# Routing arithmetic moved on VectorE, the logit difference moved to ScalarE, slot counts as six products

## The edit

The subtraction `logit_gap` on VectorE goes, and ScalarE computes exp(second - first) for each of the two token tiles from the two logits, with the first as a bias and a scale of -1. The reciprocal is written into `rows` itself, so that the copy of L801 goes. In VectorE's step the one-hot rows, the first sum and the reciprocal move behind scan 2, `gate_o` stays ahead of it, `log_norms` moves to the place right behind scan 3, and `places` (with the copy of the token numbers) moves behind `log_sigmoid` and `second_shift`. `log_norms` reads one of its two inputs from PSUM instead of SBUF, and ScalarE's logarithm is two instructions of half the width. On TensorE the 11 products of `count` become 6 wider ones, placed behind `expand_v` 0 of the next sequence, and `transpose_x` moves behind `expand_v` 1 and waits for `log_norms` instead of the logarithm.

```diff
--- before.py
+++ after.py
@@ -88,7 +88,7 @@
         sq_kv = sb("sq_kv", [P, 2 * T])
         sq_q = sb("sq_q", [P, 2, T])
         qT = sb("qT", [P, 2, T])
-        log_kv = sb("log_kv", [P, 2 * T])
+        log_k = sb("log_k", [P, T])
         log_sum, r_kv = sb("log_sum", [P, T]), sb("r_kv", [P, T])
         kT = sb("kT", [P, 2, T])
 
@@ -110,7 +110,7 @@
         top_i = sb("top_i", [P, TT, 8], u32)
         base = sb("base", [P, TT, TOP_K])
         end = sb("end", [P, TOP_K])
-        gap, e_gap, e_sum, p_one = (sb(n, [P, TT]) for n in ("gap", "e_gap", "e_sum", "p_one"))
+        e_gap, e_sum = (sb(n, [P, TT]) for n in ("e_gap", "e_sum"))
         hot = sb("hot", [P, TT, 3, EXPERTS], bf16)
         hots = sb("hots", [P, 3, EXPERTS], bf16)
         seen = sb("seen", [P, 3, EXPERTS], bf16)
@@ -156,7 +156,7 @@
             "xn_ready xT_ps xnT_ready zg_ps kv_ps q_ps gate ls_ready a_ready sig_ready silu_ready sqkv_ready sqq_ready "
             "q_ready vhi_ready vlo_ready means_ps logkv_ready logsum_ready r_ready k_ready vE_ps kv_done scan_done qs_done red_done "
             "osq_ready den_ps r_o rsilu_ready y_ready x1_ps x1_ready ln2_stats ln2 shift_ready xn2_ready "
-            "x2T_ps x2T_ready lg_ps top hot_ready hots_ready base_ready gap_ready egap pos_ps pos_read route p_chain "
+            "x2T_ps x2T_ready lg_ps top hot_ready hots_ready base_ready egap pos_ps pos_read route p_chain "
             "seen_ready rows_ready slot_ready first_sent0 first_sent1 second_sent0 second_sent1 "
             "xe0 xe1 w1_0 w1_1 w2_0 w2_1 xeT_ps xhi_ready xlo_ready w1hi_ready w1lo_ready h_ps relu_done hsq_done ye_ps y_out spread0 spread1 tagged cleared "
             "mix_in0 mix_in1 mix_in2 mix_in3 pair_sum mixed stored"
@@ -468,7 +468,8 @@
                 act.wait_ge(S["means_ps"], q + 1)
                 if since(q, 1):
                     act.wait_ge(S["logsum_ready"], q)
-                nc.scalar.activation(log_kv[:, :], FA, ACT.Ln, bias=eps_rms[:, 0:1]).then_inc(S["logkv_ready"], 1)
+                nc.scalar.activation(log_k[:, :], FA[:, 0:T], ACT.Ln, bias=eps_rms[:, 0:1]).then_inc(S["logkv_ready"], 1)
+                nc.scalar.activation(FA[:, T:2 * T], FA[:, T:2 * T], ACT.Ln, bias=eps_rms[:, 0:1]).then_inc(S["logkv_ready"], 1)
 
             def norm_kv(q):
 
@@ -519,8 +520,10 @@
                 nc.scalar.copy(xn2T[:, :], TA[:, T:2 * T]).then_inc(S["x2T_ready"], 1)
 
             def exp_gap(q):
-                act.wait_ge(S["gap_ready"], q + 1)
-                nc.scalar.activation(e_gap[:, :], gap[:, :], ACT.Exp).then_inc(S["egap"], 1)
+                act.wait_ge(S["top"], q * 2 + 1)
+                for t in range(TT):
+                    nc.scalar.activation(e_gap[:, t:t + 1], top[:, t, 0:1], ACT.Exp, bias=top[:, t, 1:2],
+                                         scale=-1.0).then_inc(S["egap"], 1)
 
             first_norms(0)
 
@@ -676,10 +679,10 @@
 
             def log_norms(q):
 
-                dve.wait_ge(S["logkv_ready"], q + 1)
+                dve.wait_ge(S["logkv_ready"], (q + 1) * 2)
                 if since(q, 1):
                     dve.wait_ge(S["r_ready"], q)
-                nc.vector.tensor_tensor(log_sum[:, :], log_kv[:, 0:T], log_kv[:, T:2 * T], ALU.add).then_inc(S["logsum_ready"], 1)
+                nc.vector.tensor_tensor(log_sum[:, :], FA[:, T:2 * T], log_k[:, :], ALU.add).then_inc(S["logsum_ready"], 1)
 
             def norm_k(q, b):
 
@@ -759,9 +762,6 @@
                 for t in range(TT):
                     last = nc.vector.max_index(top_i[:, t, :], top[:, t, :], LG[:, t * EXPERTS:(t + 1) * EXPERTS])
                 last.then_inc(S["top"], 1)
-
-            def logit_gap(q):
-                nc.vector.tensor_tensor(gap[:, :], top[:, :, 1], top[:, :, 0], ALU.subtract).then_inc(S["gap_ready"], 1)
 
             def one_hot(q):
 
@@ -784,12 +784,12 @@
 
 
             def sum_of_two(q):
-                dve.wait_ge(S["egap"], q + 1)
+                dve.wait_ge(S["egap"], (q + 1) * TT)
                 nc.vector.tensor_scalar(e_sum[:, :], e_gap[:, :], 1.0, None, ALU.add).then_inc(S["p_chain"], 1)
 
-            def chance(q):
+            def chance(q, b):
                 dve.wait_ge(S["p_chain"], q * 2 + 1)
-                nc.vector.reciprocal(p_one[:, :], e_sum[:, :]).then_inc(S["p_chain"], 1)
+                nc.vector.reciprocal(rows[:, b, :, 0, C], e_sum[:, :]).then_inc(S["p_chain"], 1)
 
 
             def own_place(q, b):
@@ -797,15 +797,15 @@
                 dve.wait_ge(S["pos_ps"], q + 1)
                 nc.vector.tensor_tensor(hot_pos[:, :, :, :], POS.rearrange("p (t k e) -> p t k e", t=TT, k=3),
                                         hot[:, :, :, :], ALU.mult).then_inc(S["pos_read"], 1)
-                dve.wait_ge(S["p_chain"], q * 2 + 2)
-                nc.vector.tensor_copy(rows[:, b, :, 0, C], p_one[:, :]).then_inc(S["rows_ready"], 1)
-                nc.vector.tensor_copy(rows[:, b, :, :, C + 1].bitcast(i32),
-                                      token_ids[:, bass.ds(q * TT, TT), :]).then_inc(S["rows_ready"], 1)
 
             def places(q, b):
                 dve.wait_ge(S["pos_read"], q + 1)
                 nc.vector.tensor_reduce(place[:, :, :], hot_pos[:, :, :, :], AX.X, ALU.add).then_inc(S["route"], 1)
-                nc.vector.tensor_tensor(rows[:, b, :, 1, C], e_gap[:, :], p_one[:, :], ALU.mult).then_inc(S["rows_ready"], 1)
+                nc.vector.tensor_copy(rows[:, b, :, :, C + 1].bitcast(i32),
+                                      token_ids[:, bass.ds(q * TT, TT), :]).then_inc(S["rows_ready"], 1)
+
+                dve.wait_ge(S["p_chain"], q * 2 + 2)
+                nc.vector.tensor_tensor(rows[:, b, :, 1, C], e_gap[:, :], rows[:, b, :, 0, C], ALU.mult).then_inc(S["rows_ready"], 1)
                 dve.wait_ge(S["hots_ready"], q + 1)
                 nc.vector.tensor_tensor(seen[:, :, :], seen[:, :, :], hots[:, :, :], ALU.add).then_inc(S["seen_ready"], 1)
                 dve.wait_ge(S["route"], q * 4 + 1)
@@ -820,13 +820,12 @@
 
                 best(s - 2)
                 best_index(s - 2)
-                logit_gap(s - 2)
                 one_hot(s - 2)
                 add_hot(s - 2)
                 norm_gate(s - 1, o)
                 gate_o(s - 1, o)
                 sum_of_two(s - 2)
-                chance(s - 2)
+                chance(s - 2, b)
                 own_place(s - 2, b)
                 places(s - 2, b)
                 residual(s - 1, o)
@@ -853,24 +852,23 @@
                     best_index(s - 2)
                 if within(s, SEQS):
                     key_value(s, b, 2)
-                if within(s - 2, SEQS):
-                    logit_gap(s - 2)
-                    one_hot(s - 2)
                 if within(s - 1, SEQS):
                     gate_o(s - 1, o)
-                if within(s - 2, SEQS):
-                    sum_of_two(s - 2)
-                    add_hot(s - 2)
                 if within(s, SEQS):
                     scan(s, b, 2)
                 if within(s - 2, SEQS):
-                    chance(s - 2)
+                    one_hot(s - 2)
+                    add_hot(s - 2)
+                    sum_of_two(s - 2)
+                    chance(s - 2, b)
                 if within(s, SEQS):
                     key_value(s, b, 3)
                 if within(s - 1, SEQS):
                     residual(s - 1, o)
                 if within(s, SEQS):
                     scan(s, b, 3)
+                if within(s + 1, SEQS):
+                    log_norms(s + 1)
                 if within(s - 1, SEQS):
                     second_stats(s - 1)
                 if within(s - 2, SEQS):
@@ -878,13 +876,12 @@
                 if within(s - 1, SEQS):
                     second_mean(s - 1)
                 if within(s + 1, SEQS):
-                    log_norms(s + 1)
+                    log_sigmoid(s + 1)
+                if within(s - 1, SEQS):
+                    second_shift(s - 1)
                 if within(s - 2, SEQS):
                     places(s - 2, b)
-                if within(s - 1, SEQS):
-                    second_shift(s - 1)
-                if within(s + 1, SEQS):
-                    log_sigmoid(s + 1)
+                if within(s + 1, SEQS):
                     norm_k(s + 1, o)
                     key_value(s + 1, o, 0)
                     silu_gate(s + 1, o)
@@ -981,7 +978,7 @@
 
                 pe.wait_ge(S["xn_ready"], q * TT + TT)
                 if since(q, 1):
-                    pe.wait_ge(S["logkv_ready"], q)
+                    pe.wait_ge(S["logsum_ready"], q)
                 for t in range(TT):
                     last = nc.tensor.transpose(FA[:, t * P:(t + 1) * P], xn[:, t, :], ident[:, :])
                 last.then_inc(S["xT_ps"], 1)
@@ -1081,16 +1078,17 @@
 
                 pe.wait_ge(S["hot_ready"], q + 1)
                 pe.wait_ge(S["seen_ready"], q + 1)
-                W = 3 * EXPERTS
-                for t in range(TT):
```

(43 more changed lines are left out.)

## What the kernel has to compute

```python
x = x + attn(layernorm(x), Wq, Wk, Wv, Wg, Wgt, Wo)    # S_t = exp(g_t) S_{t-1} + k_t^T v_t; o_t = q_t S_t
xf = layernorm(x).reshape(N, C)                        # N = 2048, C = 128
top_logits, top_idx = jax.lax.top_k(xf @ w_g.T, 2)     # E = 8 experts
router_probs = jax.nn.softmax(top_logits, axis=-1)
oh = jax.nn.one_hot(top_idx, E, dtype=jnp.int32)       # a token's place with its expert: all first
oh_t = oh.transpose(1, 0, 2).reshape(2 * N, E)         # choices are counted ahead of all second ones
pos = jnp.cumsum(oh_t, axis=0).reshape(2, N, E).transpose(1, 0, 2)
rank = jnp.sum((pos - 1) * oh, axis=-1)
valid = rank < capacity                                # capacity = 640
buf = zeros(E, capacity, C).at[top_idx, rank].add(xf * valid)
h = jnp.square(jax.nn.relu(einsum('ecd,edf->ecf', buf, c_fc)))
expert_out = einsum('ecf,efd->ecd', h, c_proj)
x = x + sum_over_choices(expert_out[top_idx, rank] * router_probs * valid)
```

## Baseline

| what | before |
| --- | --- |
| time, median of 3 (lowest to highest) | 241.33 us (241.0 to 241.67) |
| profiled execution, its own time | 239.22 us |
| span of the profiled execution | 237.3 us |
| busy: PE, DVE, ACT, POOL | 185.9, 174.6, 116.1, 125.7 us |
| chain that ended last: PE, DVE, issue, DMA, ACT | 30, 28, 19, 11, 5% |
| chain, share of DVE gap L764 | 3.2% |
| start of L764 in five successive steps | 55.97, 70.21, 84.85, 99.14, 113.03 us |
| one step, mean of the four between them | 14.27 us |

### Its profile

One profiled execution on the slowest core, in us unless ns is written; L12 is line 12 of the kernel. 1 busy time (PEld: TensorE's weight loads), 2 busy tenths in 40 slices (PEclk: granted clock), 3 DMA queues, 4 the chain that ended last, 5 costly groups with the idle time before them and its releaser, 6 DMA issues.

```text
span 237.3 us, 4223 instructions
## 1 busy us (share of the span) xinstructions
PE 185.9 (78%) x1167; PEld 158.8 (67%) x1167; DVE 174.6 (74%) x547; ACT 116.1 (49%) x289; POOL 125.7 (53%) x138
## 2 busy tenths in 40 slices
PE   6779999978798787895952796989998999997000
PEld 5358877756676656674831684989998999997000
DVE  4699899989999999999956403775865865754034
ACT  4668789576575865646053303824624525411000
POOL 8106563558596684957756450063655645666500
PEclk9979999999999999998697589999999999999855
DMA  4999900000000000001001114351633623201086
GB/s 102 295 262 203 327 30 0 0 27 23 1 34 11 22 22 0 34 15 34 11 11 45 38 45 112 100 146 45 188 89 100 191 64 132 80 29 38 29 311 219
DMA packets 24976, 20.58 MB, mean 87 GB/s; under 512 B 2336, under 2 KB 21424, under 8 KB 24960
## 3 DMA queue, kind: packets, MB, share of 16 engines
q1 hardware_dynamic: 22560, 15.89, 24.6%
q0 software_dynamic: 2400, 4.50, 5.6%
HBM read 10.34 MB, written 10.56 MB: 88 GB/s over the span
## 4 chain that ended last, share of the span: by engine, by line
PE 30%; DVE 28%; issue 19%; DMA 11%; ACT 5%; SPq 2%; POOL 1%; DVEq 1%; POOLq 1%; ACTq 0%
PE bank L1174 12%; PE wide L1162 10%; DVE state L708 6%; DMA xe<-slots 6%; DVE wide L697 3%; DVE gap L764 3%; PE bank L1149 2%; DMA xall<-L_attn_x 2%; DMA picked<-chosen 2%; PE bank L1006 2%; PE wide L1057 1%; DVE top_i L760 1%; DVE x L962 1%; DVE x L727 1%; PE bank L1007 1%
## 5 line engine op out<-in xcount | busy, mean ns | idle before, releaser
L367 POOL DMA_INDIRECT chosen<-y,tags x40 | 40.9, 1023 | 42.3 <-DVE y L928 35.5
L312 POOL TENSOR_TENSOR qs<-state,qT 128x512 f32<-128x512 f32 x32 | 40.9, 1277 | 31.8 <-DVE state L708 31.6
L339 POOL DMA_INDIRECT slots<-rows,slot x32 | 31.7, 990 | 16.5 <-issue 13.3
L708 DVE TENSOR_TENSOR_SCAN state<-decay,wide 128x512 f32<-128x512 f32 x32 | 38.7, 1209 | 0.4 <-ACT decay L433 0.2
L1174 PE MATMUL bank<-w,h 128*128 128x128 f32 x320 | 37.1, 276 | 1.7 <-issue 1.7
L1174 PEld LDWEIGHTS bank<-w,h 128*128 128x128 f32 x320 | 36.6, 192 | 1.9 <-issue 1.9
L1044 PE MATMUL wide<-qs,pick 128*128 128x256 f32 x128 | 34.4, 403 | 2.5 <-POOL qs L312 2.3
L911 DVE TENSOR_TENSOR h<-h_relu 128x640 f32<-128x640 f32 x32 | 26.4, 826 | 4.0 <-ACT h_relu L591 3.5
L1044 PEld LDWEIGHTS wide<-qs,pick 128*128 128x128 f32 x128 | 23.0, 196 | 9.2 <-POOL qs L312 5.8
L591 ACT ACTIVATE h_relu<-wide 128x640 f32<-128x640 f32 x32 | 22.1, 706 | 10.6 <-PE wide L1162 8.3
L928 DVE TENSOR_SCALAR y<-bank,tags 128x128 f32<-128x128 f32 x40 | 13.4, 348 | 18.7 <-PE bank L1174 18.7
(11 more groups left out here) (143 smaller groups left out, 385.1 us busy)
## 6 DMA issues: line engine op xcount, KB each, us to landing
slots<-empty_rows SPq DMA_DIRECT2D x8, 325.0 KB, 8.9
xe<-slots SPq DMA_DIRECT2D x8, 325.0 KB, 3.2
w<-L_ffn_c_fc SPq DMA_DIRECT2D x8, 256.0 KB, 3.9
w<-L_ffn_c_proj SPq DMA_DIRECT2D x8, 256.0 KB, 3.7
picked<-chosen SPq DMA_DIRECT2D x4, 512.0 KB, 5.3
chosen<-zero_rows SPq DMA_DIRECT2D x7, 256.0 KB, 6.5
out<-x SPq DMA_DIRECT2D x4, 256.0 KB, 2.4
chosen<-y,tags POOLq DMA_INDIRECT x40, 2.2
```

The lines of the kernel that those rows point to most:

```text
L312: nc.gpsimd.tensor_tensor(qs[:, j % 2, :].rearrange("p (e t) -> p e t", e=2), state[:, j % 2, :].rearrange("p (e t) -> p e t", e=2), qT[:, ...
L339: nc.gpsimd.indirect_dma_start(out=slots, out_offset=bass.IndirectOffsetOnAxis(ap=slot[:, b, t, c:c + 1].bitcast(u32), axis=0), in_=rows[: ...
L367: nc.gpsimd.indirect_dma_start(out=chosen, out_offset=bass.IndirectOffsetOnAxis(ap=tags[:, b, j, 1:2].bitcast(u32), axis=0), in_=y[:, b, j ...
L708: nc.vector.tensor_tensor_scan(state[:, j % 2, :], decay[:, b, :], VE[j % 2], 0.0, ALU.mult, ALU.add).then_inc(S["scan_done"], 1)
```

## Measured

Slower: a run takes 2.4% more time than it did.

| what | before | after |
| --- | --- | --- |
| time, median (lowest to highest), 4 runs each | 241.17 us (239.21 to 241.67) | 246.28 us (245.22 to 247.3) |
| ratio, 95% interval | | 1.024 (1.019 to 1.029) |
| span of the profiled execution | 237.3 us | 245.7 us |
| DVE busy | 174.6 us | 174.8 us |
| last row sent to its slot has landed | 139.47 + 2.29 = 141.76 us | 145.15 + 2.57 = 147.72 us |

The account below looks back on a forecast made before the run. VectorE's list and what holds it were taken to set the attention step of 14.27 us. Savings of 6.0 us over 5.5 steps plus 0.3 us in the tail took 241.3 to 235.0 us, range 230.5 to 239.0 us.

Parts of the forecast that it names:

- The step that failed: VectorE, attention half: remaining small operations stand where Pool sends rows or is done with its product; such operations take 0.16 us elsewhere.
- Removing the two old waits: VectorE: logit subtraction and probability copy sit out Pool products, about a microsecond each; removal gives 0.98 and 0.94 us a step.
- 11.3 us less work on VectorE: VectorE over seven steps: 7.5 + 6.0 - 14 x 0.16 us freed by removing subtraction and copy, not all expected as gain.
- The loop through Pool: Slots release Pool's dispatches, then read_out 0 and the gate product, 6.4 us after the slots; that holds gate_o and scan 2.
- a step shorter by 1.1 us: Attention half: the step of 14.27 us shrinks by about 1.1 us to 13.2 us; over 5.5 steps 6.0 us.
- The price of the order: Ahead of the slots: log_sigmoid adds an estimated 0.6 us and the wait for second_shift an estimated 0.2 us.
- the copy's wait: VectorE, at the slots: the copy waits for a Pool product until 76.99 us; removing it gives 0.94 us in the loop.
- this end: Moved operations meet Pool's products behind scan 2 and in places; with later slots about 243 us; slower by over 0.3%: 0.05.

## Afterwards

### Why the prediction was wrong

Forecast was 235.0 us (230.5 to 239.0), and the kernel took 246.28 us against 241.17 us.

**The main cause** is one instruction. The change moved the addition of the one-hot rows (24 bf16 elements, both inputs in SBUF) on VectorE behind scan 2, the third of a step's four scans. The end of scan 2 is also what releases Pool's third product with q. The addition comes 0.20 us after that end, and waits until the product is over: it takes 1.96 to 1.99 us instead of 0.16 us in five steps, and 1.28 us in the first, where Pool sends no row ahead of the product. With Pool's product held back until VectorE's small operations were done, and nothing else changed, the kernel took 234.59 us, 2.5% less than before (ratio 0.975, 0.971 to 0.979), and a step 13.41 us instead of 15.20 us. In a kernel where a small sum stood in the place of the addition and waited in some steps only, a step with the wait took 15.25 us and one without it 13.40 us, in the same execution.

**The step that failed** was the claim that "the remaining small operations stand where Pool sends rows or is done with its product", and so wait for nothing. Pool does send rows at that time: in the changed kernel its dispatch ran from 74.89 to 75.90 us, and the addition began at 75.28 us. But that was no shelter: the addition lasted 1.99 us, until the product behind the dispatch was over. In the kernel before, the same addition under the same dispatch took 0.16 us. VectorE there:

```profile
72.17 0.16 DVE L783 TENSOR_TENSOR hots<-hot 128x24 bf16<-128x24 bf16 x1
72.25 1.21 DVE L708 TENSOR_TENSOR_SCAN state<-decay,wide 128x512 f32<-128x512 f32 x1
```

Pool beside it:

```profile
71.72 1.02 POOL L339 DMA_INDIRECT slots<-rows,slot  x1 [0.17 <-issue]
73.63 1.27 POOL L312 TENSOR_TENSOR qs<-state,qT 128x512 f32<-128x512 f32 x1 [0.89 <-DVE state L708]
```

What differed was the instruction behind the dispatch. In the kernel before, scan 2 came after the addition, so the product wasn't released; in the changed kernel it was. To read who is in the way, it isn't enough to look at what runs: one has to look at what is released and next in line. What was needed stands in the program: the product waits for scan 2, and the addition was put right behind scan 2.

**Removing the two old waits** held. The subtraction of the logits (1.08 us in the mean for two elements) and the copy of a probability (0.85 us) vanished, and so did their waits for Pool. The new wait took the place of the gain: VectorE's busy time was 174.6 us before and 174.8 us after, and 164.7 us with the new wait gone. The forecast of 11.3 us less work on VectorE is near these 9.9 us; it took 14 x 0.16 us off, though both instructions are gone altogether, and with all of their 13.5 us it would have been further away.

**The loop through Pool** held as well. Slots, three dispatches, the first product of the next sequence, Pool's gate product (in `norm_gate`), and then `gate_o`: in the changed kernel slots at 82.16 us led to `gate_o`, the product of VectorE that takes the gate product's result, at 88.79 us. Forecast was a step shorter by 1.1 us; without the new wait it was 14.40 - 13.41 = 0.99 us shorter. The kernel without the wait took 234.59 us, 5.8 us less than its own runs of before, where 6.3 us less had been forecast (235.0 us).

**The price of the order**, with log_sigmoid and second_shift ahead of the slots, was put at 0.8 us a step. With this order alone undone the step was 0.57 us shorter, part of which the copy of the token numbers, which then met Pool's fourth product (0.45 us instead of 0.16 us), took back, and the kernel took 243.87 us. This counted against the change but was in the sum, and roughly at its size.

**Why slower, and not merely no faster.** One step of each of three traces, cut at the same events, shows where the time went (us):

| stretch of the step | before | changed | changed, Pool's product held back |
| --- | --- | --- | --- |
| end of Pool's gate product to end of scan 2 | 3.14 (70.32 to 73.46) | 1.59 (73.49 to 75.08) | 1.59 (69.94 to 71.53) |
| to the start of the fourth `key_value` product | -0.03 (73.43) | 2.40 (77.48) | 0.61 (72.14) |
| to the slots | 4.79 (78.22) | 4.68 (82.16) | 4.69 (76.83) |
| to the end of the next gate product | 6.60 (84.82) | 6.60 (88.76) | 6.58 (83.41) |

The first stretch became 1.55 us shorter: the subtraction and its wait are gone, and the small operations have left it. Without the new wait these take 0.64 us more in the second stretch, so the gain is 0.91 us, where 0.98 us was forecast. The third stretch holds the copy's wait, put at 0.94 us less, and the new order, put at 0.8 us more: together it became 0.10 or 0.11 us shorter, where 0.14 us was forecast. Against these stand 2.40 - 0.61 = 1.79 us of the new wait, for which the sum had nothing.

The forecast named this end, the moved operations meeting Pool's products behind scan 2 and again at the slots, at 243 us, but closed its range at 239.0 us and gave "slower" a chance of 0.05. It also priced it too low: 8 us over 5.5 steps are 1.45 us a step for two meetings, and the one that came cost 1.8 us. The wait is longer than the product of 1.29 us, as it also spans what was left of the dispatch ahead of it (75.28 to 75.90 us).

**TensorE's clock** fell below its upper level in some steps of the changed kernel (0.78 and 0.80 from 79 to 87 us), behind idle time of its products (1.27 us ahead of 79.69 us). The clock didn't make the steps longer: the step with the lower clock (0.89 in the mean from 72.75 to 88.03 us) took 15.28 us, and its neighbours at 1.00 took 15.26 us each. With the counts on TensorE alone as before, the step stayed at 15.21 us.

Two things stay open, and both concern the profiled executions. The changed kernel was 1.55 us late already at its first gate product (41.77 against 40.22 us). This is no matter of the steps: its first scan was 1.57 us late (17.52 against 15.95 us). The four kernels made from it had their first scan at 16.45 to 17.20 us, though they don't differ from it up to there, so a part varies from execution to execution; why all five came later than the kernel before isn't known. The other is the 2.4 us in the experts.

The Trainium skill, SBUF — State Buffer, section "Who interferes with whom", says that a VectorE instruction with two SBUF inputs contends with a GpSimd instruction that reads SBUF, that a tensor_scalar can enter a mode that contends too, and that the one that issues first keeps the shared ports for its whole length. The traces agree on both kinds of instruction: the addition waited 1.97 us, and a sum of one input and a constant, put in its place, 2.02 us. They agree on the order only if a product counts as issued once it is released and next in line: by start times the addition (75.28 us) was ahead of the product (75.94 us). The same section says that a tensor_reduce does not contend, and one that ran under a product of Pool's (at 78.24 us, with the slots put back ahead of log_sigmoid) took 0.17 us.

### What to carry to other kernels

To find a place on VectorE that is free of Pool's products, look at what Pool has in line: here a product whose last semaphore had come held VectorE up while another instruction was still running ahead of it. Small operations on SBUF should not stand right behind the instruction that releases such a product; either they go ahead of it, or the product is made to wait for them, which here made it start 0.13 instead of 0.04 us behind the dispatch and gave back 1.8 us a step. When a wait is removed in several places at once, follow each moved instruction to its new neighbour, as one that is hit can cost as much as those that were freed (here 1.79 us a step, against 0.91 us for one of the two old waits). And when a rival end is named, work out what one meeting would cost, the rest of the instruction ahead included, before giving it little chance.

### What the runs showed that was not expected

- A wait of VectorE can begin while Pool runs no product: from 75.28 us under a dispatch until 75.90 us, and on through the product until 77.23 us. With the product not yet released, the same addition at the same 0.39 us into the dispatch took 0.17 us. That a released product holds VectorE up ahead of its start is inferred from this pair and from the edit between them, not seen by itself; starts and ends on Pool are the rougher ones of a trace, though the addition ended within 0.05 us of the product in every step.
- It is a race within some tens of nanoseconds. An operation with two inputs in SBUF that began 0.08 us after the end of scan 2 (`base`, 75.16 us) did not wait; a sum on two elements that began 0.15 to 0.16 us after it waited in 4 of 6 steps and passed in 2; the addition, 0.20 us after it, waited in all 6.
- The wait falls on a sum of one input and a constant (2.02 us for 128x2 f32) as on the addition of two inputs.
